# Cross attention 1 unrolled by 128-row tiles, and three divisions of softmax handed to GpSimd

## The chip, the cores and the metric

The kernel runs on one core of a Trainium2 chip. The metric is device time in microseconds for one execution. TensorE (PE in the profile) multiplies matrices, VectorE (DVE), ScalarE (ACT) and GpSimd (POOL) work elementwise, and SyncE (SP) issues the DMAs. TensorE writes only PSUM, here cut into eight banks of 128 partitions by 512 floats. Each engine carries out its own instructions in order and meets the others at semaphores.

## The reference

Two decoder layers run on x of shape (8, 512, 256), in float32. Each layer adds to x a causal or plain self-attention (16 heads of 16), then a cross attention to 64 context rows per batch, then a feed-forward part. The part that is rewritten is the cross attention of layer 1, with 16 heads of 64:

```python
def _L1_xattn_ref(queries, keys, values, indicators, Wq, Wk, Wv, Wo):
    Q = (queries @ Wq).reshape(b, nq, H, HD).transpose(0, 2, 1, 3)
    K = (keys @ Wk).reshape(b, s, H, HD).transpose(0, 2, 1, 3)
    V = (values @ Wv).reshape(b, s, H, HD).transpose(0, 2, 1, 3)
    probs = softmax(Q K^T / sqrt(HD)) * indicators[:, None, None, :]
    ctx = (probs @ V).transpose(0, 2, 1, 3).reshape(b, nq, H * HD)
    return ctx @ Wo
```

`queries` is the layer-normed x, `keys` and `values` are both the context (64 rows of 256 per batch).

## The kernel before, in words

The stages follow each other with a barrier between them: self-attention a0, cross attention x0 (layer 0), self-attention a1 (inside the feed-forward block of layer 0), routing and experts, self-attention a2, cross attention x1 (layer 1), and the last feed-forward part.

**Cross attention 1** (`gated_cross_attention`, lines 1341 to 1616). The weights are folded: for each batch WK = Wq K^T (per head) and VW = V Wo (with the gate), so that a tile of 128 rows needs only scores = rows times WK, softmax, a transpose of the probabilities, and output = probabilities times VW. One "turn" of a loop works on three batches at once: the back half (transposes L1470 and output L1486) of one batch, the scores (L1477) of the next, and the front (context L1493, row transposes L219, keys and values L1501, folds of K L1508 and of V L1515) of the one after that. `schedule` (L1368) writes out the order, the same on every engine, and deals the steps in turn onto three PSUM units of two banks each. The first two and the last two turns are written out, the six between them are a loop over pairs. In a turn VectorE finds the row maximum (L1601), subtracts it (L1603), sums (L1566) and inverts (L1568), masks K and V into block-diagonal form (L1587), copies the V fold out of PSUM (L1595), normalizes the next rows (L196) and adds the output to x (L1612, once per batch). ScalarE does the exponential (L1542) and the copies of transposes (L1536), rows (L1551) and K folds (L1555). GpSimd scales the probabilities (L1426). All four weights, 1 MB each, must be in before the stage starts (L257), and a batch's 64 context rows are loaded after that (L1409).

**Cross attention 0** (`cross_attention`, lines 951 to 1337) is written out for 32 tiles of 128 rows, without a loop. `plan` (L998) makes one list of steps that every engine walks through. Scores use PSUM units 0 and 1 in turn; everything else is a `side` step that uses units 2 and 3 in turn, and waits until the reader of the step two places before it on the same unit is done. In the order of a batch, tile 0 has the sides turn, rows, out; tile 1 turn, queries; tile 2 turn, context, keys; tile 3 mix, turn, values. `apply` (ScalarE, L1230: the layer norm of the batch two ahead) follows the keys at tile 2.

**Self-attentions** (`attention`, lines 300 to 947), also written out from one list. A step handles a group of four heads and one block of 128 keys: exponentials (ScalarE L807), maxima for a later group (VectorE L888), then the product with V (L745) two steps late. Once in four steps `norm` on VectorE transposes the product (L895), inverts the sums (L897), multiplies (L898, into `joined`) and, every second time, transposes back (L903, into `OT`). The V projection is taken out of PSUM by VectorE with its bias (L918). `sides` (L424) places projections and outputs among the steps; they use PSUM banks 6 and 7, as the product with V does.

Of the kernel before, what the change touches and what calls it, by code (L numbers as in the profile page):

```python
# [37 lines left out]
P = 128  # L38
# [77 lines left out]
SEMS = """weights_loaded x_loaded stats_ready rstd_ready xn_ready xT_ready xnT_ready qk_ready hi_ready v_ready v_done  # L116
max_done exp_done pv_ready ot_done out_ready x_done dve_link pool_link const_ready ctx_loaded ctxT_ready
ctxT_done kT_ready kbd_done q_done s_ready shift_done xexp_done p_done pT_ready pT_done hid_ready gate_done
h_done lg_ready lg_done route_a route_b route_c route_d scatter_done xl_loaded0 xl_loaded1 xh_whole w_loaded0
w_loaded1 y_done y_stored xh_stored out_stored w_used slots_ready split_done xl_free ctx_free y_free w_pe  # L120
w_act w_dve xh_ready rs_ready wk_ready wk_done vw_ready vw_half vw_whole xs_free xs_loaded0 xs_loaded1
v_loaded0 v_loaded1 v_free s_read""".split()
# [4 lines left out]
ones_ready bias_loaded kept_out stats_ready rstd_ready apply_done bias_in add_done out_ready x_done dve_link pool_link""".split()  # L127
# [3 lines left out]
pT_done mix_ready mix_done out_ready x_done zero_in dve_link pool_link""".split()  # L131


def bass_decoder(nc, a, out):
    ctx = ExitStack()
    with ctx:
# [163 lines left out]
        def attention(tag, wqk_d, wv_d, wo_d, causal, alibi=False, qk_bias_d=None, v_bias_d=None, o_bias_d=None,  # L300
# [4 lines left out]
            with st:  # L305
# [4 lines left out]
                v_bias = sb(st, tag + "v_bias", [P, D])  # L310
# [16 lines left out]
                joined = sb(st, tag + "joined", [P, S])  # L327
# [68 lines left out]
                def plan():  # L396
# [26 lines left out]
                    for b in range(B):  # L423
                        sides = {}  # L424
                        if b + 1 < B:
                            sides[1, 2] = ("v", b + 1, 0)
                            sides[1, 3] = ("v", b + 1, 1)
                        if b:
                            sides[0, 3] = ("out", b - 1, 0)
                            sides[1, 1] = ("out", b - 1, 1)  # L430
# [10 lines left out]
                        for g in range(4):  # L441
                            for kt in range(QT):
# [33 lines left out]
                    step("norm", B - 1, 3)  # L476
                    side(6, "out", B - 1, 0)
# [12 lines left out]
                with nc.Block() as block:  # L490
                    @block.sync
                    def _(sp):
# [4 lines left out]
                        if qk_bias_d is not None:  # L497
                            n += load(sp, qk_bias[:], qk_bias_d)
                            n += load(sp, v_bias[:], broadcast_rows(v_bias_d, D))
# [73 lines left out]
                    def _(pool):  # L573
# [9 lines left out]
                        if qk_bias_d is None:  # L583
                            nc.gpsimd.memset(qk_bias[:], 0.0)
# [1835 lines left out]
```

## Time and profile before

| | |
|---|---|
| median of 3 runs | 3180.89 us (3178.75 to 3181.65) |
| profiled execution | 3179.72 us, its span 3178.1 us |
| PE busy | 2802.9 us, 88% of the span |
| DVE busy | 1700.6 us, 54% |
| ACT busy | 1041.5 us, 33% |
| POOL busy | 522.5 us, 16% |
| stage a0, x0, a1 | 0 to 482, 482 to 718, 718 to 1297 us |
| stage a2, x1 | 1968 to 2452, 2452 to 2891 us |

Busy time of an engine is the union of its instructions. A share says little by itself: each stage has its own limit. The rows below name, for an instruction, how long its engine sat idle before it and which instruction of another engine ended that.

### The profile page before, as it was taken

What the parts mean: (1) busy time and instruction counts of PE and PEld (TensorE: products, weight loads), DVE (VectorE), ACT (ScalarE), POOL (GpSimd) and SP (SyncE); (2) the same over time, 40 slices, a digit from 0 to 9 for tenths busy, and PEclk for the clock granted to TensorE, in tenths of its full rate; (3) what the DMA queues carried; (4) which work ended last, traced back from release to release, by engine and by line L of the source; (5) the groups of instructions that cost most, each with busy time, mean ns of one, the idle gap of its engine ahead of it and who ended that gap; (6) DMA issues with size and microseconds to landing.
All of it is one profiled execution on the core that took longest, in us unless ns stands there. A gap on an engine that the chain in (4) does not pass through costs nothing. (4 is left out here: it accounts for less than half of the span.)

```text
span 3178.1 us, 39705 instructions
## 1 busy us (share of the span) xinstructions
PE 2802.9 (88%) x15460; PEld 1673.1 (53%) x15460; DVE 1700.6 (54%) x2787; ACT 1041.5 (33%) x1360; POOL 522.5 (16%) x632
## 2 busy tenths in 40 slices
PE   7999997885899889699989996899998799996999
PEld 3445444552232223366678885455554677774555
DVE  5777775766888888333101111677776355542232
ACT  2434444541555555212122221344443122221110
POOL 2223224432221110002100001201000121110000
PEclk8999998996999999799999998899999799998999
DMA  6234222101111111210065554525241000000000
GB/s 98 35 49 53 30 27 68 45 1 45 49 45 35 34 40 36 100 43 32 21 199 186 180 178 119 70 34 68 35 54 47 12 3 1 2 0 30 20 13 20
DMA packets 152148, 171.16 MB, mean 54 GB/s; under 512 B 24876, under 2 KB 138668, under 8 KB 151980
## 3 DMA queue, kind: packets, MB, share of 16 engines
q1 hardware_dynamic: 147016, 154.54, 21.4%
q0 software_dynamic: 4992, 14.69, 1.6%
q8 instruction: 95, 1.56, 0.2%
q14 instruction: 45, 0.37, 0.0%
HBM read 88.69 MB, written 25.17 MB: 36 GB/s over the span
## 5 line engine op out<-in xcount | busy, mean ns | idle before, releaser
L888 DVE TENSOR_REDUCE a1Mx<-ps 128x2 f32<-128x1024 f32 x256 | 306.1, 1214 | 32.1 <-PE ps L722 28.9
L807 ACT ACTIVATE a1Pt<-ps 128x1024 f32<-128x1024 f32 x256 | 257.1, 1022 | 200.8 <-PE ps L700 200.3
L888 DVE TENSOR_REDUCE a2Mx<-ps 128x4 f32<-128x512 f32 (+2 forms) x192 | 196.7, 1040 | 53.2 <-PE ps L682 53.1
L888 DVE TENSOR_REDUCE a0Mx<-ps 128x4 f32<-128x512 f32 (+2 forms) x192 | 196.9, 1041 | 51.8 <-PE ps L682 50.6
L807 ACT ACTIVATE a0Pt<-ps 128x1024 f32<-128x1024 f32 (+1 forms) x192 | 164.1, 880 | 168.1 <-PE ps L705 166.5
L807 ACT ACTIVATE a2Pt<-ps 128x1024 f32<-128x1024 f32 (+1 forms) x192 | 164.1, 880 | 162.2 <-PE ps L682 162.2
L2109 PE MATMUL ps<-e_w,e_hT 128*128 128x256 f32 x768 | 172.2, 382 | 12.3 <-ACT e_hT L2136 12.3
L2136 ACT ACTIVATE e_hT<-ps,e_b 128x256 f32<-128x256 f32 x192 | 80.5, 470 | 300.9 <-PE ps L2100 300.9
L682 PE MATMUL ps<-mask_q,identb 128*128 128x128 bf16 (+2 forms) x704 | 175.8, 250 | 0.0
L2100 PE MATMUL ps<-e_xsT,e_w 128*128 128x256 f32 x768 | 171.4, 382 | 3.0 <-DMA e_w<-L_ffn_W 3.0
L2109 PEld LDWEIGHTS ps<-e_w,e_hT 128*128 128x128 f32 x768 | 144.0, 190 | 36.7 <-ACT e_hT L2136 18.1
L2100 PEld LDWEIGHTS ps<-e_xsT,e_w 128*128 128x128 f32 x768 | 147.1, 192 | 23.6 <-issue 3.4
L745 PE MATMUL ps<-a1Pt,a1V 128*32 128x512 f32 x1024 | 138.1, 612 | 12.3 <-DVE a1kept L940 5.8
L656 POOL TENSOR_SCALAR_AFFINE_SELECT a0Pt<-a0Pt 128x512 f32<-128x512 f32 x128 | 80.9, 635 | 311.1 <-ACT a0Pt L807 310.3
L727 PE MATMUL ps<-a0K,a0Q 65*128 65x384 f16 (+3 forms) x512 | 119.2, 313 | 11.2 <-DVE a0Mx L888 11.1
L696 PE MATMUL ps<-a1Q,a1K 64*128 64x512 f16 x512 | 100.8, 390 | 24.9 <-DVE a1Mx L888 22.8
L1477 PE MATMUL ps<-x1WK,x1rowsT 128*128 128x512 f32 x256 | 114.6, 601 | 7.6 <-DVE read_mark L1607 6.2
L727 PE MATMUL ps<-a2K,a2Q 68*128 68x384 f16 (+3 forms) x512 | 114.3, 304 | 7.4 <-DVE a2Mx L888 7.1
L1795 PE MATMUL ps<-m_XT,m_w 128*128 (+1 forms) x256 | 116.4, 610 | 1.1 <-PEq L85 1.1
L1804 PE MATMUL ps<-m_w,m_hT 128*128 128x256 f32 x512 | 112.5, 380 | 4.6 <-ACT m_hT L1833 3.1
L722 PE MATMUL ps<-a1K,a1Q 64*128 64x512 f16 x512 | 99.4, 388 | 18.2 <-ACT a1Pt L807 14.1
L1486 PE MATMUL ps<-x1VW,x1PT 128*128 128x256 f32 x512 | 112.5, 380 | 1.1 <-ACT x1PT L1536 1.1
(290 smaller groups left out, 5100.5 us busy)
## 6 DMA issues: line engine op xcount, KB each, us to landing
e_w<-L_ffn_W SPq DMA_DIRECT2D x48, 1024.0 KB, 7.6
a0Q<-a0parts SPq DMA_DIRECT2D x64, 128.0 KB, 4.1
a0K<-a0parts SPq DMA_DIRECT2D x64, 128.0 KB, 5.9
a1Q<-a1parts SPq DMA_DIRECT2D x128, 64.0 KB, 2.6
a1K<-a1parts SPq DMA_DIRECT2D x128, 64.0 KB, 2.6
a2Q<-a2parts SPq DMA_DIRECT2D x64, 128.0 KB, 4.0
a2K<-a2parts SPq DMA_DIRECT2D x64, 128.0 KB, 5.8
sorted_rows<-x0zeros SPq DMA_DIRECT2D x8, 768.0 KB, 3.9
```

The source lines that it names most:

```text
L682: return nc.tensor.matmul(ps[:, k, 0:n].rearrange("p (h w) -> p h w", w=w)[:, :, at:at + P], identb[:], mask[:].rearrange("p (o n) -> p o ...
L696: nc.tensor.matmul(ps[:, 2 * bank + i, :], Ks[b % 2][rows, 2 * g + j // 2, kt * P:(kt + 1) * P], Qs[b % 2][rows, 2 * g + j // 2, :], start ...
L727: last = nc.tensor.matmul(ps[:, k, o:o + w], Qs[b % 2][0:R_MAX, h, qt * P:(qt + 1) * P], Ks[b % 2][0:R_MAX, h, 0:w], start=(o == 0), stop= ...
L745: last = nc.tensor.matmul(ps[32 * j:32 * j + 32, 6 + g % 2, q0[kt]:S], V[b % 2][:, kt, 4 * g + j, :], Pt[n % 3][:, j, 0:S - q0[kt]], start ...
L807: nc.scalar.activation(to[:, hs[0]:hs[-1] + 1, 0:w], unit_view(bank, len(hs), w), ACT.Exp, scale=1.0 / math.sqrt(HD)).then_inc(A["exp_done ...
L888: nc.vector.reduce_max(cols, unit_view(bank, len(hs), w), AX.X).then_inc(A["max_done"], 1)
L1477: last = nc.tensor.matmul(unit(u)[:, n * 512:(n + 1) * 512], rowsT[par][:, k, i * P:(i + 1) * P], WK[par][:, k, n * 512:(n + 1) * 512], st ...
L1486: last = nc.tensor.matmul(unit(u)[:, t * D:(t + 1) * D], PT[:, c, t * P:(t + 1) * P], VW[1 - par][:, c, :], start=(c == 0), stop=(c == NC ...
L1795: last = nc.tensor.matmul(unit(u)[:, j * S:(j + 1) * S], w1[:, k, c * P:(c + 1) * P], XT[:, bass.ds(b, 1), k, :].rearrange("p o n -> p (o ...
L1804: last = nc.tensor.matmul(unit(u)[:, t * D:(t + 1) * D], hT[:, c, t * P:(t + 1) * P], w2[:, c, :], start=(c == 0), stop=(c == NH - 1))
L2100: last = nc.tensor.matmul(unit(u)[:, q * MT_ROWS:(q + 1) * MT_ROWS], w1[par][:, k, c * P:(c + 1) * P], xsT[:, k, :], start=(k == 0), stop= ...
L2109: last = nc.tensor.matmul(unit(u)[:, t * D:(t + 1) * D], hT[:, c, t * P:(t + 1) * P], w2[par][:, c, :], start=(c == 0), stop=(c == NH - 1))
```

## The change

Cross attention 1 is written out by tiles of 128 rows in the manner of cross attention 0 (one list of steps, scores on PSUM units 0 and 1, sides on units 2 and 3). The context rows of two batches are transposed together, so that keys and values are made for two batches by the same number of matmuls, with 128 columns in place of 64. Keys are no longer masked: each K fold is two matmuls with 64 rows of contraction, one on the upper and one on the lower half of the partitions, into different banks. ScalarE takes the layer norm of rows (as `apply`), the copy of keys and the gated copy of the V fold; VectorE keeps the copy of values. Only Wk and Wq^T are awaited at the start. In cross attention 0 the context step moves from tile 2 to tile 1, ahead of the queries, and mix from the head of tile 3 to the end of tile 2. In the self-attentions the multiplication of `norm` goes to GpSimd, which also adds the bias of V (softmax rows sum to one, so the bias can be added after); the transpose back becomes a step `final`, two steps later; the copy of V goes to ScalarE, without bias, and moves from group 1 to group 0; the output moves within group 1; `joined` is doubled, and the bias of V is loaded by four DMAs of 32 partitions.

```diff
 # attention: plan
-                            sides[1, 2] = ("v", b + 1, 0)
-                            sides[1, 3] = ("v", b + 1, 1)
+                            sides[0, 2] = ("v", b + 1, 0)
+                            sides[0, 3] = ("v", b + 1, 1)
                         if b:
-                            sides[0, 3] = ("out", b - 1, 0)
-                            sides[1, 1] = ("out", b - 1, 1)
+                            sides[1, 1] = ("out", b - 1, 0)
+                            sides[1, 2] = ("out", b - 1, 1)
...
+                                if kt == 3 and g in (0, 2) and (b or g):
+                                    step("final", b - (g == 0), int(g == 0))
 # attention: GpSimd
+                            elif kind == "norm":
...
+                                pool.wait_ge(A["recip_ready"], n)
+                                last = nc.gpsimd.tensor_tensor(
+                                    out=half, in0=blocks[:, :, 0:HD],
+                                    in1=rr.rearrange("p (n o) -> p n o", o=1).broadcast_to([P, S // 32, HD]), op=ALU.mult)
+                                if v_bias_d is not None:
...
+                                    last = nc.gpsimd.tensor_tensor(
+                                        out=half, in0=half,
+                                        in1=v_bias[:, g, :].rearrange("p (o c) -> p o c", o=1).broadcast_to([P, S // 32, HD]),
+                                        op=ALU.add)
+                                last.then_inc(A["joined_ready"], 1)
 # attention: VectorE
+                                nc.vector.reciprocal(rr, blocks[:, :, HD]).then_inc(A["recip_ready"], 1)
+                            elif kind == "final":
+                                b, i = arg
+                                dve.wait_ge(A["joined_ready"], 2 * n)
+                                nc.vector.transpose(OT[:, i, :], joined[i][:]).then_inc(A["ot_done"], 1)
 # cross attention 0: plan
                             elif t == 1:
+                                side("context", b + 1)
                                 side("queries", b + 1)
                             elif t == 2:
-                                side("context", b + 1)
                                 side("keys", b + 1)
...
+                        if t == 2 and 0 <= b - 1 < B:
+                            side("mix", b - 1)
+                        if b + 1 < B and t == 3:
+                            side("values", b + 1)
 # cross attention 1: plan
+                    step("stats", 0)
+                    step("apply", 0)
+                    side("context", 0)
+                    side("rows", 0)
+                    step("stats", 1)
+                    side("keys", 0)
+                    step("apply", 1)
+                    for i in range(4):
+                        side("fold_k", 0, i)
+                    side("values", 0)
+                    for n in range(4 * B + 4):
+                        b, t = n // 4, n % 4
+                        front = b // 2 + 1
+                        if b < B:
+                            step("scores", b, t, unit_no=n % 2)
+                        if b < B and t == 1 and b + 2 < B:
+                            step("stats", b + 2)
+                        if 0 <= n - 3 < 4 * B:
+                            side("turn", (n - 3) // 4, (n - 3) % 4)
+                        if t == 0 and b + 1 < B:
+                            side("rows", b + 1)
+                        if b < B and t in (1, 2):
+                            side("fold_v", b, t - 1)
+                        if 2 * front < B and b < B:
+                            if b % 2 == 0 and t == 1:
+                                side("context", front)
+                                side("keys", front)
+                            elif b % 2 == 0 and t >= 2:
+                                side("fold_k", front, t - 2)
+                            elif b % 2 == 1 and t <= 1:
+                                side("fold_k", front, t + 2)
+                            elif b % 2 == 1 and t == 3:
+                                side("values", front)
+                        if t == 2 and b + 2 < B:
+                            step("apply", b + 2)
+                        if 0 <= n - 4 < 4 * B:
+                            side("out", (n - 4) // 4, (n - 4) % 4)
 # cross attention 1: TensorE
+                                for c in range(NC // 2):
+                                    for e in range(2):
+                                        rows = slice(XHD * e, XHD * e + XHD)
+                                        chunk = (NC // 2) * (i % 2) + c
+                                        last = nc.tensor.matmul(unit(u)[:, e * 512 + c * P:e * 512 + (c + 1) * P],
+                                                                wqT[rows, chunk, (i // 2) * P:(i // 2 + 1) * P],
+                                                                Kp[rows, chunk, :], start=True, stop=True)
...
+                                        last = nc.tensor.matmul(
+                                            unit(u)[:, m * 512:(m + 1) * 512], rowsT[b % 2][:, k, t * P:(t + 1) * P],
+                                            WK[b // 2 % 2][:, k, m * 8:(m + 1) * 8, b % 2, :],
+                                            start=(k == 0), stop=(k == DC - 1))
 # cross attention 1: ScalarE
+                            elif kind == "turn":
+                                act.wait_ge(C["pT_ready"], n)
+                                nc.scalar.activation(PT[n % 2][:].rearrange("p c n -> p (c n)"), unit(u), ACT.Copy)\
+                                    .then_inc(C["pT_done"], 1)
+                                if waiting:
+                                    exp_of(waiting.pop())
```

## Rows read from the trace of the kernel before

**Rows 1.** Stretches: length, busy time and instructions of PE, PEld, DVE, ACT, POOL; clock, DMA.
```profile
718.00:1297.00 579.00, 484.13 (x3040) 159.90 (x3040) 454.99 (x640) 286.45 (x304) 97.38 (x125) 0.95 0.12 40
...
2452.00:2891.00 439.00, 393.78 (x2000) 308.38 (x2000) 205.33 (x312) 90.18 (x96) 70.72 (x48) 0.93 0.03 11
```

**Rows 2.** The same view, one turn of cross attention 1's loop.
```profile
2584.00:2633.00 49.00, 46.91 (x252) 36.45 (x253) 25.81 (x39) 11.13 (x12) 8.84 (x6) 1.00 0.01 2
```

**Rows 3.** Groups by line, six turns of x1: PE busy us, mean ns, idle before.
```profile
L1486 PE MATMUL ps<-x1VW,x1PT 128*128 128x256 f32 x384 | 84.5, 381 | 0.0
L1477 PE MATMUL ps<-x1WK,x1rowsT 128*128 128x512 f32 x192 | 84.4, 592 | 0.0
L1470 PE MATMUL ps<-ident,x1Pq 128*128 128x128 f32 x192 | 25.5, 298 | 10.5 <-PEq L85 10.5
L1508 PE MATMUL ps<-x1Kd,x1wqT 128*128 128x128 f32 x192 | 22.7, 277 | 0.0
L1501 PE MATMUL ps<-x1ctxT,x1wv 128*128 128x64 f32 x192 | 22.4, 275 | 0.0
...
L1515 PE MATMUL ps<-x1wo,x1Vd 128*128 128x256 f32 x96 | 21.7, 379 | 0.0
```

**Rows 4.** Timeline of x1 (start, us, instruction, idle before): maximum and exponential.
```profile
2591.15 1.22 DVE L1601 TENSOR_REDUCE x1top<-ps 128x16 f32<-128x1024 f32 x1 [7.58 <-PE ps L1477]
...
2593.67 1.06 ACT L1542 ACTIVATE x1Pq<-x1Pq 128x1024 f32<-128x1024 f32 x1 [4.80 <-DVE x1Pq L1603]
```

**Rows 5.** Timeline: first and last work of x1, and the next stage's loads.
```profile
2467.08 1.38 DVE L196 TENSOR_SCALAR xn<-X,mv,rstd 128x256 f32<-128x256 f32 x4 [13.22 <-SPq L257]
...
2496.61 3.70 PE L1477 MATMUL ps<-x1WK,x1rowsT 128*128 128x512 f32 x8 [1.38 <-DVE x1VW L1595]
...
2888.49 1.22 DVE L1612 TENSOR_TENSOR X<-X,ps 128x1024 f32<-128x1024 f32 x1 [19.64 <-PE ps L1486]
2891.26 0.37 SPq L246 DMA_DIRECT2D f_wi<-w_gate  x1
...
2899.85 0.96 DVE L2294 TENSOR_SCALAR f_wg<-f_wi 128x1536 f32<-128x1536 int32 x1 [10.13 <-SPq L257]
```

**Rows 6.** Timeline of TensorE in a1: matmuls on 64 rows, then on 32 columns.
```profile
958.38 0.38 PE L700 MATMUL ps<-a1max_rows,a1all_max 64*128 64x512 f16 x2
...
958.60 0.38 PE L722 MATMUL ps<-a1K,a1Q 64*128 64x512 f16 x2
...
958.91 1.06 PE L745 MATMUL ps<-a1Pt,a1V 128*32 128x512 f32 x8
```

**Rows 7.** Timeline of x0, from the queries of one batch to its values.
```profile
557.07 3.60 PE L1164 MATMUL ps<-xnT,x0wq 128*128 128x512 f32 x8
557.27 1.02 ACT L1253 ACTIVATE x0PT<-ps 128x1024 f32<-128x1024 f32 x1 [3.87 <-PE ps L1184]
...
566.33 1.10 PE L1142 MATMUL ps<-x0ctxT,x0wk 128*128 128x64 f32 x8 [2.85 <-ACT x0ctxT L1234]
...
570.33 2.08 ACT L1230 ACTIVATE xn<-X,x0neg_mean,rstd 128x256 f32<-128x256 f32 x4 [4.06 <-POOL x0neg_mean L1095]
...
572.31 1.00 ACT L1259 ACTIVATE x0OT<-ps 128x1024 f32<-128x1024 f32 x1
...
573.37 1.13 PE L1148 MATMUL ps<-x0wv,x0ctxT 128*128 128x256 f32 x4 [1.28 <-ACT x0OT L1259]
```

**Rows 8.** Groups by line in a1: VectorE's multiplication and its copy of V.
```profile
L898 DVE TENSOR_TENSOR a1joined<-a1turned,a1recip 128x256 f32<-128x256 f32 x32 | 14.6, 457 | 1.1
...
L918 DVE TENSOR_TENSOR a1V<-ps,a1v_bias 128x512 f32<-128x512 f32 x16 | 11.0, 690 | 9.6 <-PE ps L777 9.6
```

**Rows 9.** Waits of TensorE by stage (a0, a1, a2): us in total, times, longest.
```profile
PE ps L727 <- DVE a0Mx L888: 11.1, 11, 1.6
...
PE ps L696 <- DVE a1Mx L888: 22.8, 34, 1.4
...
PE ps L727 <- DVE a2Mx L888: 7.1, 10, 1.1
```

More of the change, by code:

```diff
@@ L1015, in plan @@
                             step("stats", b + 2)
-                        if t == 3 and 0 <= b - 1 < B:
-                            side("mix", b - 1)
                         if 0 <= n - 3 < 4 * B:
@@ L1364, in gated_cross_attention @@
-                top = [sb(st, f"x1top{i}", [P, QT, H]) for i in range(2)]
-                rs = [sb(st, f"x1rs{i}", [P, QT, H]) for i in range(2)]
-                PT = sb(st, "x1PT", [P, NC, S])
-                def schedule(back, mid, front):
-                    order = [("turn", t) for t in range(QT)] + [("scores", 0), ("stats", 0), ("scores", 1), ("apply", 0)]
-                    order += [("scores", 2), ("context", 0), ("output", 0), ("scores", 3), ("sums", QT - 1), ("rows", 0)]
-                    order += [("keys", 0), ("values", 0), ("fold_k", 0), ("fold_k", 1), ("fold_v", 0), ("fold_v", 1)]
-                    n, steps = 0, []
-                    for kind, arg in order:
-                        if (back if kind in ("turn", "output") else mid if kind in ("scores", "sums") else front):
-                            steps.append((kind, arg, n % 3))
-                        n += kind not in ("stats", "sums", "apply")
-                    return steps
@@ new lines, in gated_cross_attention, with step, side @@
+                top = sb(st, "x1top", [P, QT, H])
+                rs = sb(st, "x1rs", [P, QT, H])
+                PT = [sb(st, f"x1PT{i}", [P, NC, P]) for i in range(2)]
+                steps = []
+                count = {}
+                def step(kind, *arg, unit_no=None):
+                    count[kind] = count.get(kind, 0) + 1
+                    steps.append((kind, arg, count[kind], unit_no))
+                shared = {"at": 0}
+                def side(kind, *arg):
+                    step(kind, *arg, unit_no=2 + shared["at"] % 2)
+                    shared["at"] += 1
@@ L1432, in _, with link @@
-                        turns(pool, turn)
+                        for i in range(2):
+                            last = nc.gpsimd.memset(Vd[i][:], 0.0)
+                        last.then_inc(C["consts_ready"], 1)
+                        pool.wait_ge(C["consts_ready"], 1)
+                        at = {"link": 0}
+                        def link(last):
+                            last.then_inc(C["pool_link"], 1)
+                            at["link"] += 1
+                            pool.wait_ge(C["pool_link"], at["link"])
```

486 lines of the change are left out of this document (247 added, 239 removed).

## The prediction

> **What bounds the kernel now.** I read the table of stretches by stage first, to see which engine has no room in which stage; then, inside a stage, the groups by line for prices, the waits for the owner of each gap, and the timeline for the order of one turn. In x1 the reader is to see TensorE at 394 of 439 us with VectorE under half [rows 1]; a turn of its loop takes 49.0 us, of which TensorE works 46.9, so 2.1 are lost where the loop jumps back (the transposes' idle time, released by PE's own queue: 10.5 us in six turns) [rows 2, 3]. x1 is thus bound by TensorE's work, and by its seams. a1 is another case: TensorE 484 and VectorE 455 of 579 us [rows 1], each waiting for the other in turn. x0 is bound by a chain that runs through all engines once per batch [rows 7], below.
>
> **x1, the work.** Six turns give per batch: output 14.1, scores 14.1, turn 4.25, K fold 3.8, values 3.7 (the keys are the same matmuls with another weight: 3.7), V fold 3.6 [rows 3]; the rows' transposes and the context add 1.4. That is 48.7 against 46.9 busy, since groups overlap at their seams; I use 0.96 of each: per tile of 128 rows scores 3.4, output 3.4, turn 1.0, rows 1.0, half a V fold 1.75; keys or values 3.6.
>
> Keys and values: a record with 64 columns takes as long (22.4 us for 192) as a K fold's with 128 (22.7 for 192) [rows 3], so making two batches at once costs what one cost. Two batches save 3.6 + 3.6 = 7.2 us. K folds: 32 matmuls on half the rows in place of 32 on all. In a1, two 64-row matmuls of 512 columns, on different halves, follow two others after 0.22 us [rows 6], what one alone takes at that width (512 columns, 2.4 GHz). So halves run side by side, and a quarter of the folds of two batches takes 0.95 instead of 1.8; if they did not, 1.8. The trace has no float32 pair on two halves; these are the two ends, and I take 0.95, the nearest row's behaviour.
>
> The Trainium skill (TensorEngine Tiling (Array Packing), Key Properties) speaks against the small tiles: changing the tiling mode drains TensorE. The trace agrees, and shows the price: from a 64-row matmul to a 32-column one it is 0.31 us from start to start, where within the mode it is 0.22 [rows 6]. 16 fold steps with two changes at 0.09 would add 2.9 us; by that rule the sum below would be 3 us higher were those steps not waiting for ScalarE anyway.
>
> **x1, the waits that are added.** Each side step waits for the reader of the one two places back, and ScalarE now does nearly all reading. From the end of a tile's scores, VectorE starts after 0.2 (as a reader does at 557.07 to 557.27 [rows 7]), and the exponential starts 2.5 after that [rows 4]: 2.7. From the end of a turn's transposes, their copy is done 1.2 later and TensorE goes on at 1.3 (557.07 to 558.29) [rows 7]. Count from the end of the turn, which is 1.0 after the scores: turn copied 1.2; exponential 1.7 to 2.75; then the V fold's copy (or the rows') to 3.8, release at 3.9; then, where there is one, the context's copy, release at 4.3. TensorE by then has done less, and stands. The steps, scores + turn + (time until out or keys may start) + rest:
> - even batch: tile 0: 3.4+1.0+1.3+3.4 = 9.1 (out waits for the turn's copy); tile 1: 3.4+1.0+4.3+3.6+3.4 = 15.7 (keys wait for the context behind the V fold's copy); tile 2: 3.4+1.0+3.9+3.4 = 11.7; tile 3: 9.1.
> - odd batch: 11.7, 11.7, then 3.4+1.0+1.75+3.4 = 9.55, then with values 3.4+1.0+3.6+3.4 = 11.4.
>
> A pair takes 90.0 us, 45.0 per batch, where a turn took 49.0. Work alone would be 41; 4 per batch are new waits behind ScalarE. This is why the small tiles hardly matter: with 1.8 per fold step, TensorE arrives later at the same releases, and the pair grows by under 1 us.
>
> The last two batches have no front: 9.1+9.55+9.55+7.8 = 36 and 7.8+9.55+9.55+7.8 = 34.7. The tail (three turns with outputs, and one output) costs 16.6, what the first three tiles lack. Sum 3 x 90.0 + 36 + 34.7 + 1 (last addition) = 342 from first scores to end. Before it was 2889.7 - 2496.6 = 393 [rows 5]. Gain 51.
>
> **x1, the start.** Before, the weights were in at 2467.1 [rows 5], 15 us after the stage began. Half of the weights and the context are 2.2 MB; the next stage's three loads of 0.79 MB each were issued from 2891.3 and usable at 2899.85 [rows 5], so 8.4 us, 6.6 earlier. From there to the first scores it was 29.5. The first V fold (3.6) no longer lies there, nor the context load behind the weights; but two rounds of `apply` (2.1 each [rows 7]) and two more copies by ScalarE do. I take 24.5, between 21 and 29.5. The wait for Wv and Wo is covered by keys and folds. Gain 6.6 + 5 = 11.6. Together x1 goes from 438 to 375: -62, with -45 to -72 as ends.
>
> **x0, the moved steps.** Keys lose their wait for the context (2.85 per batch), but values wait for the copy of mix, and that copy stands on ScalarE behind `apply`, which itself waits 4.06 us for GpSimd's norm, itself behind that tile's scaling [rows 7]. All three stay in that order, so tile 2 to values still takes 12.9 us, and the wait only moves. What is new is at tile 1: the context takes the unit that the queries had, and the queries get that of the turn just before them, so they wait for its copy: 558.4 instead of 557.07, 1.3 us [rows 7]. Seven batches: +9. Nothing hides it, since ScalarE's chain starts from tile 2's scores. Ends -3 (if the chain shortens after all) and +20 (if the longer single idle stretch, over 4 us where two shorter ones were, lowers the granted clock).
>
> **Self-attentions.** VectorE loses per batch four multiplications (0.46) and two copies of V (0.69, and 0.6 of standing before each) [rows 8]: 4.4 us per batch of a1. How much reaches the end is bounded by TensorE's waits for VectorE's maxima: 22.8 in a1, 11.1 in a0, 7.1 in a2, all stage [rows 9]. ScalarE gets the V copies, and their standing, ahead of exponentials that TensorE needs. I take about half: a1 -11, a0 -5, a2 -4. GpSimd's multiplication is not in this trace in that shape; between VectorE's 0.46 and, with the bias added as a second one, twice a quarter of a 128x1024 scaling (six GpSimd instructions of a turn, four of them such, take 8.84 us [rows 2], so at most 2.2 each), it is 0.5 to 1.1, and two steps of over 3 us lie before `final`, so it costs only at the three tails, +0.5 each. Four bias loads in place of one delay a0's start by some 1.5. Sum -18; ends -50 (all of TensorE's waits for VectorE, of which these rows are the largest) and +10.
>
> **Sum.** -62 + 9 - 18 = -71; against the profiled execution, 3179.7, that is 3109. The median of the runs shown, 3180.9, lies 1.2 above it, so I say 3110.
>
> **Rivals.**
> 1. *VectorE's relief passes through whole* in the self-attentions: -50 instead of -18, giving 3078. For it: in a1 TensorE and VectorE take turns. Against: part of the waits on banks 6 and 7 stays where it is, and ScalarE inherits the V copies.
> 2. *ScalarE becomes the seam*: self-attentions gain nothing, x0 costs 20, x1 gains only 50: 3150. For it: every wait I found in the new x1 and x0 ends at a ScalarE copy. Against: it is busy 90 of 439 us in x1 [rows 1].
> 3. *Slower: strided reading of WK.* The scores' moving operand now comes in runs of 64 floats with gaps of the same length. If TensorE read it at half speed, scores would cost 14.1 more per batch, 113 us, giving 3180 - 71 + 113 = 3222. It decides from a slowdown of 1.63 times. No float32 row reads so; nothing in the trace speaks for it.
> 4. *The 64-row pairs don't overlap*: not what the change says, yet under 5 us by the step count, so inside the forecast.
>
> **How the numbers follow.** Forecast 0.60 (its own range 3090 to 3135), rival 1 0.14, rival 2 0.20, rival 3 0.04, 0.02 for what I don't see. 8 in 10 lie between 3070 and 3150. Two executions of this kernel can be told apart from about 0.2%, 6 us: faster 0.94, same 0.02, slower 0.04.
>
> **What would show it.** Period of two batches in x1 about 90 us, with idle time of TensorE before keys and output released by ScalarE's x1VW, x1ctxT and x1PT; records of the K fold starting in pairs; score records still 0.43 us apart; x0's queries idle 1.3 us behind x0PT, and values still behind x0OT; in a1 fewer waits for a1Mx. It is wrong if scores take longer per record, if x0 gets shorter, or if the self-attentions move by more than 50 us together.

## The result

The changed kernel takes 3095.2 us (median of four runs, 3087.8 to 3097.8), beside 3180.8 for the kernel before in the same session: a ratio of 0.9726, 95% interval 0.9711 to 0.9742. That is 86 us less; 3110 was forecast, with 3070 to 3150 as range. The profiled execution took 3097.8 us, with a span of 3096.0.

A stage's length is read from the timeline of SyncE's queue: each stage begins with its first loads (columns: start, length, engine, line, transfer). In the changed kernel:

```profile
472.55 1.19 SPq L1063 DMA_DIRECT2D x0ctx<-ctx  x2
...
2433.53 0.38 SPq L1450 DMA_DIRECT2D x1ctx<-ctx  x1
...
2807.79 0.38 SPq L243 DMA_DIRECT2D f_wi<-w_gate  x1
```

The same queue gives the stages of every other run:

| kernel | time, us | ratio to before, 95% | a0 | x0 | a1 to experts | a2 | x1 |
|---|---|---|---|---|---|---|---|
| before | 3180.8 | | 481.6 | 238.0 | 1248.8 | 483.6 | 439.3 |
| after | 3095.2 | 0.9711 to 0.9742 | 472.6 | 249.9 | 1233.7 | 477.4 | 374.3 |
| x0old | 3079.1 | 0.9669 to 0.9712 | 464.6 | 238.5 | 1235.2 | 473.3 | 371.6 |
| x0_apply_late | 3072.3 | 0.9648 to 0.9695 | 460.5 | 229.0 | 1234.1 | 474.2 | 374.7 |
| folds_by_half | 3087.3 | 0.9686 to 0.9723 | 467.8 | 252.7 | 1232.5 | 474.5 | 375.4 |
| vfold_on_vector | 3109.5 | 0.9754 to 0.9804 | 464.9 | 250.0 | 1233.3 | 477.6 | 394.5 |
| x1_third_unit | 3076.9 | 0.9653 to 0.9685 | 473.0 | 249.7 | 1233.3 | 473.4 | 363.6 |
| x1_alone | 3118.4 | 0.9785 to 0.9833 | 475.5 | 240.8 | 1252.3 | 483.1 | 373.7 |
| v_on_vector | 3090.6 | 0.9702 to 0.9742 | 466.6 | 250.0 | 1233.6 | 479.1 | 373.7 |
| norm_on_vector | 3120.3 | 0.9793 to 0.9826 | 486.6 | 250.1 | 1243.5 | 477.3 | 377.9 |
| norm_on_vector_no_bias | 3087.7 | 0.9684 to 0.9729 | 457.3 | 250.0 | 1236.6 | 480.2 | 373.3 |
| v_and_norm_on_vector_no_bias | 3085.3 | 0.9675 to 0.9715 | 457.2 | 253.5 | 1239.2 | 474.0 | 371.6 |
| old_order_no_bias | 3124.3 | 0.9795 to 0.9842 | 474.5 | 253.2 | 1249.8 | 483.3 | 373.6 |
| third_units_and_late_apply | 3047.4 | 0.9556 to 0.9592 | 464.2 | 227.0 | 1235.4 | 476.7 | 354.9 |

The names are those of the runs told below. The times are medians of 4 or 5 runs, and each ratio is to the kernel before in the same session (3179.3 to 3182.7 us); the stages are those of one profiled execution each. Seven of these kernels have the same self-attentions as the changed one: their a0 lies between 460.5 and 473.0, their a2 between 473.3 and 477.6, their stretch from a1 to the experts between 1232.5 and 1235.4. So much a stage differs by itself; a0 is the least certain. Its seven values fall into two groups by the clock that TensorE was granted between 60 and 120 us: 460.5 to 464.9 us at 0.94 or 0.95, and 467.8 to 473.0 us at 0.78 or 0.79.

**x1** gives 65 us. By stretch (length; busy time and instructions of PE, PEld, DVE, ACT, POOL; granted clock; DMA share, GB/s), a1 and x1 as in [rows 1], then two short stretches at the start of two groups of keys:

```profile
722.00:1284.00 562.00, 479.53 (x3040) 160.37 (x3040) 429.14 (x592) 294.74 (x320) 140.01 (x189) 0.95 0.13 41
2434.00:2808.00 374.00, 341.22 (x1736) 254.28 (x1736) 159.70 (x240) 126.14 (x144) 75.44 (x66) 0.97 0.04 13
2474.76:2477.00 2.24, 2.24 (x10) 2.24 (x11) 0.63 (x5) 0.00 (x0) 0.97 (x1) 0.50 0.00 0
2644.50:2647.00 2.50, 2.42 (x13) 2.42 (x14) 0.71 (x6) 0.02 (x1) 1.05 (x1) 0.59 0.02 7
```

TensorE's work in x1 falls from 394 to 341 us, and 33 us of idle time are left, 12 of them in the stage's first 28 us. By line (PE busy us, mean ns, idle before and who ended it), beside [rows 3], which covered six turns of eight:

```profile
L1593 PE MATMUL ps<-x1VW,x1PT 128*128 128x256 f32 x512 | 116.7, 381 | 11.6 <-ACT x1VW L1648 5.3 <-ACT x1rowsT L1631 4.6 <-ACT x1PT L1652 1.0
L1573 PE MATMUL ps<-x1WK,x1rowsT 128*128 128x512 f32 x256 | 115.3, 593 | 0.0
L1530 PE MATMUL ps<-x1ctxT,x1wk 128*128 128x128 f32 x128 | 20.3, 334 | 7.2 <-ACT x1ctxT L1626 7.2
L1542 PE MATMUL ps<-x1Kp,x1wqT 64*128 64x128 f32 x256 | 18.1, 283 | 2.5 <-ACT x1Kp L1635 1.1 <-ACT x1WK L1640 0.8 <-ACT x1PT L1652 0.5
L1530 PE MATMUL ps<-x1ctxT,x1wv 128*128 128x128 f32 x128 | 15.0, 276 | 0.3 <-ACT x1WK L1640 0.3
```

Scores cost per record what they did, 593 ns beside 592. The 10.5 us at the loop's jump are gone, and three waits for ScalarE have come: x1VW 5.3, x1rowsT 4.6, x1ctxT 7.2. The timeline of TensorE shows where they stand, here a turn with a K fold behind it, an odd batch's tile 0 (without its turn and rows), and the next even batch's tile 1:

```profile
2576.57 1.04 PE L1584 MATMUL ps<-ident,x1Pq 128*128 128x128 f32 x8
2577.53 1.16 PE L1542 MATMUL ps<-x1Kp,x1wqT 64*128 64x128 f32 x16
...
2582.34 3.60 PE L1573 MATMUL ps<-x1WK,x1rowsT 128*128 128x512 f32 x8
...
2587.92 1.16 PE L1542 MATMUL ps<-x1Kp,x1wqT 64*128 64x128 f32 x16 [0.24 <-ACT x1PT L1652]
2590.60 3.69 PE L1593 MATMUL ps<-x1VW,x1PT 128*128 128x256 f32 x16 [1.52 <-ACT x1rowsT L1631]
2594.13 3.60 PE L1573 MATMUL ps<-x1WK,x1rowsT 128*128 128x512 f32 x8
...
2636.04 3.60 PE L1573 MATMUL ps<-x1WK,x1rowsT 128*128 128x512 f32 x8
2639.47 1.04 PE L1584 MATMUL ps<-ident,x1Pq 128*128 128x128 f32 x8
2640.35 1.89 PE L1554 MATMUL ps<-x1wo,x1Vd 128*128 128x256 f32 x8
...
2644.58 5.47 PE L1530 MATMUL ps<-x1ctxT,x1wk 128*128 128x128 f32 x32 [2.12 <-ACT x1ctxT L1626]
2653.34 3.60 PE L1573 MATMUL ps<-x1WK,x1rowsT 128*128 128x512 f32 x8
```

Tile 0 takes 11.8 us from scores to scores, tile 1 17.3. In tile 1 the keys stand 2.12 us behind x1ctxT, and then take 5.47 us, where the values, the same number of matmuls, take 3.74: in the 2.5 us behind the standing the granted clock is 0.59. Keys are made three times among the tiles, and this is the third. The first time, after a standing of 2.99 us, the granted clock is 0.50, TensorE's lower level (1.2 of 2.4 GHz). The second time it stays at 1.00 in the 2.5 us from 2554.10, after the same standing of 2.12 us, and the keys take 3.84 us:

```profile
2554.12 3.84 PE L1530 MATMUL ps<-x1ctxT,x1wk 128*128 128x128 f32 x32 [2.12 <-ACT x1ctxT L1626]
```

That tile 1 takes 15.7 us from scores to scores (2545.59 to 2561.25).

**x0** loses 12 us. Its timeline, answering [rows 7]:

```profile
562.78 2.07 ACT L1248 ACTIVATE xn<-X,x0neg_mean,rstd 128x256 f32<-128x256 f32 x4 [4.33 <-POOL x0neg_mean L1113]
564.76 1.00 ACT L1277 ACTIVATE x0OT<-ps 128x1024 f32<-128x1024 f32 x1
565.81 1.68 PE L1166 MATMUL ps<-x0wv,x0ctxT 128*128 128x256 f32 x4 [4.18 <-ACT x0OT L1277]
567.28 3.07 PE L1192 MATMUL ps<-x0Kd,x0qT 128*128 128x512 f32 x4
579.92 3.67 PE L1182 MATMUL ps<-xnT,x0wq 128*128 128x512 f32 x8 [0.98 <-ACT x0PT L1271]
```

The two standings of 2.85 and 1.28 have become one of 4.18 ahead of the values, still behind the copy of mix that stands behind `apply`; the values and the scores behind it take 1.68 and 3.07 us instead of 1.13 and 1.88; and the queries stand 0.98 behind x0PT.

**Self-attentions** give 30 us in this profile. TensorE's waits for the maxima (us in total, times, longest), answering [rows 9], and one in a1 for a DMA that has grown:

```profile
PE ps L748 <- DVE a0Mx L917: 1.0, 2, 0.5
...
PE ps L717 <- DMA a1max_rows<-a1mx: 9.0, 7, 3.3
PE ps L717 <- DVE a1Mx L917: 6.1, 14, 1.1
...
PE ps L748 <- DVE a2Mx L917: 0.9, 2, 0.5
```

11.1 has become 1.0, 22.8 has become 6.1, and 7.1 has become 0.9; the wait for the row maxima's DMA in a1, 1.4 before, is now 9.0.

### The profile page after: what moved, and what is told of

It is laid out like the page before. It is cut to its first block and busy times, and to the rows that moved or that the text cites. A ratio compares the mean times of both kernels' runs of the same rounds, so it can differ in the third digit from the quotient of the medians.

```text
span 3096.0 us, 39081 instructions
## 1 busy us (share of the span) xinstructions
PE 2753.5 (89%) x15196; PEld 1625.5 (53%) x15196; DVE 1572.3 (51%) x2571; ACT 1102.4 (36%) x1456; POOL 629.5 (20%) x809
## 5 line engine op out<-in xcount | busy, mean ns | idle before, releaser
L1493 POOL TENSOR_TENSOR x1Pq<-x1Pq,x1rs 128x1024 f32<-128x1024 f32 x32 | 60.8, 1901 | 273.9 <-DVE x1rs L1673 273.9
```

## The experiments

Theory: x1 gained by less work of TensorE, and what is left there are waits behind ScalarE; x0 lost by its new order; the self-attentions gained because VectorE has less to do. The rivals stand with each run.

**1. Does the sum split by parts?** x1_alone: the kernel before, with `gated_cross_attention` alone from the changed one.

> The kernel before with cross attention 1 alone rewritten; self-attentions and x0 as before. Theory: the parts add up: x1 374 us against 439, everything else as before (a0 481, x0 238, a1 to experts 1249, a2 484): 3181 - 65 = 3115. Rival: part of x1's gain, or of the self-attentions', comes from how the stages follow each other; then the stages differ from these by more than 3 us.

Measured 3118.4 us, x1 373.7, a1 to experts 1252.3, a2 483.1, x0 240.8, a0 475.5. x1's gain, 65.6 us, is its own and the same as in the whole change. Among the stages that were not touched, a1 to the experts (+3.5) and a0 (-6.1) differ by more than the 3 us that the rival named. Their code is unchanged, so this is put down to their spread; in the sum it cancels.

**2. x0's order.** x0old:

```diff
-                            elif t == 1: side("context"), side("queries")
-                            elif t == 2: side("keys"), ctx_load, apply, side("mix", b - 1)
-                            else: side("values")
+                            elif t == 1: side("queries")
+                            elif t == 2: side("context"), side("keys"), ctx_load, apply
+                            else: side("mix", b - 1), turn, side("values")
```

> The changed kernel with only x0's old order of steps put back (context and keys at tile 2, mix at the head of tile 3). Theory: the new order alone made x0 longer (249.9 us against 238.0), through one standing of TensorE of 4.2 us per batch in place of two shorter ones, a later x0PT copy ahead of the queries (1.0 each), and the lower clock behind the long standing. So x0 goes back to 238 +- 1, its granted clock from 0.93 to 0.96, and the kernel to about 3083. Rival: x0's loss comes from what surrounds it (the state in which a0 leaves the clock); then x0 stays at 248 to 250 and the time at 3095.

x0 went back to 238.5 us: the order alone cost it 11.5. The granted clock of the stage came back from 0.93 to 0.95.

x0_apply_late keeps the new order and moves `apply` behind `mix`:

```diff
                                 side("keys", b + 1)
                                 if b + 2 < B:
                                     step("ctx_load", b + 2)
-                                    step("apply", b + 2)
                         if t == 2 and 0 <= b - 1 < B:
                             side("mix", b - 1)
+                        if b + 2 < B and t == 2:
+                            step("apply", b + 2)
```

> The changed kernel with x0's `apply` one step later in every engine's order, behind `mix` instead of ahead of it. Theory: the values wait only because the copy of mix stands on ScalarE behind `apply`, which waits for GpSimd. With the copy ahead, the 16.7 us of four batches (4.2 each, seven times: 29 us) go, and nothing else is as late, since `apply` is not needed before the rows of the next tile 0: x0 falls from 250 to 225-230 and its clock rises to 0.96 or more; the time falls to about 3072. Rival: whatever stands behind `apply` becomes the wait (the copy of tile 3's turn, then its exponential): x0 stays within 5 us of 250.

x0 fell to 229.0 us. Its timeline shows the copy of mix ahead of `apply`, the values with no standing and in 1.03 us, and what is late next, tile 0's turn behind the copy of tile 3's, which now stands behind `apply`:

```profile
569.10 1.03 ACT L1278 ACTIVATE x0OT<-ps 128x1024 f32<-128x1024 f32 x1 [0.45 <-PE ps L1211]
571.67 1.03 PE L1167 MATMUL ps<-x0wv,x0ctxT 128*128 128x256 f32 x4
572.98 2.08 ACT L1249 ACTIVATE xn<-X,x0neg_mean,rstd 128x256 f32<-128x256 f32 x4 [2.86 <-POOL x0neg_mean L1114]
576.11 1.06 PE L1203 MATMUL ps<-ident,x0Pq 128*128 128x128 f32 x8 [1.70 <-ACT x0PT L1272]
```

So the new order was not bad in itself: with `apply` one step later it beats the old one by 9 us, and the changed kernel by 21.

**3. Do the 64-row folds overlap, and does it matter?** folds_by_half:

```diff
-                                for c in range(NC // 2):
-                                    for e in range(2):
+                                for e in range(2):
+                                    for c in range(NC // 2):
```

> The changed kernel with the K fold's 64-row matmuls in the order of all of the upper half, then all of the lower half, so that no two neighbours lie on different halves. Theory: a fold step's 16 records then take 1.9 us (16 x 0.118, as before the change) instead of 1.1, but TensorE arrives at the same releases, so only the four steps of the start count: x1 grows by 3 to 5 us of 373.8. Rival: TensorE's work bounds x1, all 16 steps count: +13 us. Second rival: halves did not overlap anyway: records and stage unchanged.

The odd batch's tile 0 again, in this kernel:

```profile
2577.02 3.60 PE L1573 MATMUL ps<-x1WK,x1rowsT 128*128 128x512 f32 x8
2582.61 1.71 PE L1542 MATMUL ps<-x1Kp,x1wqT 64*128 64x128 f32 x16 [0.24 <-ACT x1PT L1652]
2585.29 3.69 PE L1593 MATMUL ps<-x1VW,x1PT 128*128 128x256 f32 x16 [0.97 <-ACT x1rowsT L1631]
2588.82 3.60 PE L1573 MATMUL ps<-x1WK,x1rowsT 128*128 128x512 f32 x8
```

A fold step takes 1.71 us in place of 1.16, so neighbours on two halves did run side by side. The output's standing behind x1rowsT shrinks from 1.52 to 0.97 by just that, and the tile takes 11.80 us, as before. x1 is 375.4, among the 371.6 to 377.9 of the same code elsewhere in the table: the gain of the paired folds is spent in waits. The 3 to 5 us that the fold steps at the start were expected to cost do not stand out of that spread.

**4. Is ScalarE the seam?** vfold_on_vector:

```diff
-                                nc.scalar.activation(VW[b % 2][...], unit(u), ACT.Copy, scale=side_gate[:, b:b + 1])
+                                nc.vector.tensor_scalar(VW[b % 2][...], unit(u), side_gate[:, b:b + 1], None, ALU.mult)
```

> The changed kernel with x1's copy of the V fold (a scaling by the gate, 128x1024) on VectorE instead of ScalarE. Theory: x1's remaining losses are waits behind ScalarE (TensorE waits 7.2 us for x1ctxT, 5.3 for x1VW, 4.6 for x1rowsT), and VectorE is busy 160 of 374 us; the x1VW waits go and the keys' wait shortens by one copy: x1 loses 5 to 10 us (364 to 369), and the time falls to about 3088. Rival: the releases are set by the chain from scores to exponential, the wait is renamed, and x1 stays at 372 to 375.

The theory fell: x1 became 20 us longer. The timeline of an odd tile 1 shows why (VectorE's steps, then TensorE's output):

```profile
2601.08 1.22 DVE L1696 TENSOR_REDUCE x1top<-ps 128x16 f32<-128x1024 f32 x1 [3.01 <-PE ps L1573]
2603.48 1.21 DVE L1665 TENSOR_REDUCE x1rs<-x1Pq 128x16 f32<-128x1024 f32 x1
2606.57 1.25 DVE L1709 TENSOR_SCALAR x1VW<-ps,x1side 128x1024 f32<-128x1024 f32 x1
2607.97 6.39 PE L1593 MATMUL ps<-x1VW,x1PT 128*128 128x256 f32 x16 [3.22 <-DVE x1VW L1709]
```

The copy itself costs little more than on ScalarE (1.25, beside 1.10), but on VectorE it stands behind the sums of the tile before and, in tile 1, the statistics of another batch; it starts 5.5 us after the maximum began. The output stands 3.22 us and then takes 6.39 us instead of 3.69. In the whole stage TensorE waits 25.9 us for x1VW, 13.2 of them ahead of the keys, where the changed kernel waits 12.5 us for x1VW and x1ctxT together; and its work takes 348 us instead of 341, at a granted clock of 0.95 instead of 0.97. An engine that is busy 160 of 374 us can still be late at this place.

x1_third_unit leaves every operation on its engine and changes where side steps write. While a tile's sides run, the unit of the next scores lies idle; the second side of each tile gets it. In tile 1 of even batches the context's transposes also move ahead of the V fold:

```diff
+                        shared["here"], shared["idle"] = 0, (n + 1) % 2      # per tile
                 def side(kind, *arg):
-                    step(kind, *arg, unit_no=2 + shared["at"] % 2)
-                    shared["at"] += 1
+                    shared["here"] += 1
+                    if shared["here"] == 2:
+                        step(kind, *arg, unit_no=shared["idle"])
+                    else:
+                        step(kind, *arg, unit_no=2 + shared["at"] % 2)
+                        shared["at"] += 1
...
+                        if 2 * front < B and b < B and b % 2 == 0 and t == 1:
+                            side("context", front)
                         if b < B and t in (1, 2):
                             side("fold_v", b, t - 1)
...
-                                side("context", front)
                                 side("keys", front)
```

> The changed kernel with x1's second side step of each tile in the scores' unit that lies idle until the next scores (three units in turn for the side steps, not two); at tile 1 of even batches the context's transposes stand ahead of the V fold. Nothing else moves, ScalarE copies the same tiles. Theory: TensorE waits in x1 because a side step needs the PSUM unit of the one two places back; with a third unit the waits for x1VW (5.3 us) and x1rowsT (4.6) go and that for x1ctxT (7.2) falls to about 3, with it the half-clock keys behind it: x1 from 374 to 358-364, the time to about 3083. Rival: ScalarE's queue itself is the seam; the waits come back under x1PT or x1ctxT and x1 stays within 3 us of 374.

x1 is 363.6 us, 3076.9 for the whole. The waits for x1VW and x1rowsT have left the table of waits; the keys stand 1.99, 1.11 and 1.12 us and take 3.84 us each time. What is new stands in the first tiles, which have no output behind the K fold: scores wait for its copy, twice. The waits of TensorE in x1 (us in total, times, longest):

```profile
PE ps L1579 <- ACT x1WK L1646: 5.5, 2, 2.8
PE ps L1536 <- ACT x1ctxT L1632: 4.2, 3, 2.0
```

and the keys in the timeline, answering those of 2644.58 above:

```profile
2635.36 3.84 PE L1536 MATMUL ps<-x1ctxT,x1wk 128*128 128x128 f32 x32 [1.12 <-ACT x1ctxT L1632]
```

ScalarE's copies are the same in number and length; that the waits for x1VW and x1rowsT go shows that the two units in turn made them. The keys' wait for x1ctxT met two changes, the third unit and the earlier context, and the run does not tell them apart.

**5. What gained in the self-attentions?** Two runs put one of the moved operations back on VectorE. v_on_vector:

```diff
-                                nc.scalar.activation(V[b % 2][...], ps[:, bank, :]..., ACT.Copy)
+                                nc.vector.tensor_copy(V[b % 2][...], ps[:, bank, :]...)
```

> The changed kernel with the self-attentions' copy of V back on VectorE (a plain copy; the multiplication stays on GpSimd). Theory A: each us taken from VectorE counts alike; V's copies are 1.4 us of work and up to 1.2 of standing of the 4.4 per batch that left it, so somewhat over half of a gain comes back: the stretch from a1 to the experts from 1233.7 to 1240-1243, TensorE's wait for a1Mx from 6 to 13-16 us, a2 from 474-477 to 478-480. Theory B (rival): the multiplications, which stand between a transpose and the next maximum four times per batch, brought all of it: a1 and a2 move by less than 2 us. Both give a time between 3095 and 3112.

a1 to experts 1233.6, the time 3090.6: V's copy on ScalarE gained nothing (a2's 479.1 is 1.5 above the same code's longest).

norm_on_vector (multiplication and addition of V's bias on VectorE instead of GpSimd):

> The changed kernel with the self-attentions' multiplication (and, in a0 and a1, the addition of V's bias behind it) back on VectorE, V's copy left on ScalarE. Theory A: four multiplications per batch (0.46 each) and in a0 and a1 four additions of about the same length stand on VectorE again: a2, which has no bias, loses 2 to 4 us, the stretch from a1 to the experts 10 to 15, all through waits for the maxima. Theory B (rival): V's copies were what cost, and VectorE has room for the rest: a1 and a2 move by less than 2 us.

It cost 25 us: 10 from a1 to the experts, 14 to 26 in a0 (by the spread of a0; 14 to 19 beside the three profiles whose granted clock between 60 and 120 us was like its own, 0.79), and nothing beyond the spread in a2, which has no bias. The by-line view of a1 shows both operations at the same price:

```profile
L909 DVE TENSOR_TENSOR a1joined<-a1turned,a1recip 128x256 f32<-128x256 f32 x32 | 14.7, 458 | 1.1
L916 DVE TENSOR_TENSOR a1joined<-a1joined,a1v_bias 128x256 f32<-128x256 f32 x32 | 13.8, 430 | 1.2
```

That a2 did not move spoke against the multiplication, but did not settle it. So the same without the addition, norm_on_vector_no_bias:

> As norm_on_vector (the self-attentions' multiplication back on VectorE), but V's bias is not added at all in a0 and a1, so that VectorE has the four multiplications per batch and nothing else more than in the changed kernel. Theory A: the four multiplications (0.46 each, 15 us of VectorE in a1) are what the change gained from; the stretch from a1 to the experts goes from 1233.7 to 1238-1243, a0 by 5 us or more. Theory B: the 10 us that norm_on_vector lost in a1 came from the additions behind them; here a1 and a0 stay within 2 us of the changed kernel.

and with V's copy back on VectorE as well, v_and_norm_on_vector_no_bias, which gives VectorE the work it had before the change:

> Both the multiplication and V's copy back on VectorE, V's bias left out in a0 and a1: VectorE has the work that it had before the change, in the new order of steps (V's copy at tiles 2 and 3 of the first group, output and last transpose one step later). Theory A: the share of work decides; the stages go back to before: a1 to experts 1247-1250, a2 483, a0 near 480. Theory B (rival): the new order brought a part; then a1 stays at 1240 or less and a2 at 478 or less.

Neither became slower than the changed kernel: 3087.7 and 3085.3 us. With VectorE's load as before, a1 to experts is 1239.2 and a2 474.0, where before had 1248.8 and 483.6; a0 is 457.2, with norm_on_vector_no_bias's 457.3 the shortest of all. In norm_on_vector_no_bias a1 to the experts is 1236.6, 7 us less than with the additions: VectorE had room for nearly all of the multiplication, 0.46 us a group, but not for another 0.43 behind it. Less work of VectorE is thus not what the self-attentions gained from, except for some 5 us in a1 (in the changed kernel 1233.7). What remained was the order of their steps; old_order_no_bias puts it back on top:

```diff
-                            sides[0, 2] = ("v", b + 1, 0)
-                            sides[0, 3] = ("v", b + 1, 1)
+                            sides[1, 2] = ("v", b + 1, 0)
+                            sides[1, 3] = ("v", b + 1, 1)
-                            sides[1, 1] = ("out", b - 1, 0)
-                            sides[1, 2] = ("out", b - 1, 1)
+                            sides[0, 3] = ("out", b - 1, 0)
+                            sides[1, 1] = ("out", b - 1, 1)
                                     step("norm", late // 16, late // 4 % 4)
-                                if kt == 3 and g in (0, 2) and (b or g):
-                                    step("final", b - (g == 0), int(g == 0))
+                                    if late // 4 % 2:
+                                        step("final", late // 16, late // 4 % 4 // 2)
```

> As v_and_norm_on_vector_no_bias (the multiplication and V's copy on VectorE, V's bias left out in a0 and a1), with the old order of the self-attentions' steps as well: V's product at tiles 2 and 3 of the second group, the output at (0, 3) and (1, 1), the last transpose right behind the second multiplication. What is then left of the change in the self-attentions is the second `joined` buffer and the missing addition. Theory: the order of the steps brought the self-attentions' gain; TensorE's wait for a0Mx goes back from 2.3 to about 11 us, for a1Mx from 10 to 22, a0 to 470-482, the stretch from a1 to the experts to 1247-1252, a2 to 483; the time to 3110-3125. Rival: something else that the runs have in common with the changed kernel brought it (the second buffer, the loads at the start); then the stages stay at 457, 1239 and 474, the time at 3085.

3124.3 us, 39 more, 37 of it in the three self-attentions (a0 +17.3, a1 to experts +10.6, a2 +9.3). TensorE's waits for the maxima of a0 and a1 in the new order:

```profile
PE ps L727 <- DVE a0Mx L888: 2.3, 3, 1.3
...
PE ps L696 <- DVE a1Mx L888: 10.1, 18, 0.9
```

and in the old one:

```profile
PE ps L727 <- DVE a0Mx L888: 10.9, 10, 1.6
...
PE ps L696 <- DVE a1Mx L888: 21.7, 32, 1.4
```

With the same work on VectorE, only its place among the steps differs, and the waits for a0Mx are 2.3 or 10.9 us, those for a1Mx 10.1 or 21.7. In a0 the waits are half of the 17 us: TensorE's work takes 419.9 instead of 411.3 us, at a granted clock of 0.97 instead of 0.99. Which of the three moves (V's product a group earlier, the output a step later, the last transpose off the second multiplication) does it was not tried apart, and neither was the old order with less work on VectorE.

**6. A version that beats both.** third_units_and_late_apply: x1's third unit (in the first tiles for the context alone), a third unit for x0's context, keys and rows, and x0's `apply` behind tile 3's turn.

> The changed kernel with x1's third unit for side steps (from the first output on; in the first tiles only for the context), the same for x0's context, keys and rows, and x0's `apply` one more step later, behind tile 3's turn. By the waits that two earlier runs left: x0 loses per batch 1.0 ahead of the queries, 1.7 ahead of tile 0's turn and 0.3 ahead of the output, seven times 3.0 = 21 us of 229, so 208 to 213; x1 loses the 5.5 us ahead of the first scores and the half-clock scores behind them (3.5) of 363.6: 354 to 358. The kernel: 3095 - 39 - 18 = 3038 (3030 to 3050). Rival: TensorE is then continuously busy and VectorE or ScalarE in x0 (159 and 109 of 229 us) sets the period: x0 stays at 220 or more, 3050.

3047.4 us, 0.9574 of the kernel before (0.9556 to 0.9592) and 48 us below the changed one. x1 is 354.9, as expected. x0 missed: 227.0, not 208 to 213. The timeline shows two new waits of 1.3 us per batch in place of those removed:

```profile
573.46 1.98 PE L1196 MATMUL ps<-x0Kd,x0qT 128*128 128x512 f32 x4 [1.31 <-DVE x0Kd L1320]
581.08 1.09 PE L1178 MATMUL ps<-ident,xn 128*128 128x128 f32 x8 [1.30 <-ACT xn L1252]
```

The keys now lie in the unit that tile 3's scores take, and only mix (1.9 us) runs in between; and the rows come up to a later `apply`. As in x1's first tiles, the third unit pays only where enough other work of TensorE stands between the side step and the scores.

## Why the prediction was right, and where it was not

**Right in total, not in its parts.** Forecast -71, measured -82 between the two profiles. x1 -65 (forecast -62), x0 +12 (+9), self-attentions -30 (-18), the rest +1. That x0 came so near is luck, as two errors cancel in it; the -18 rests on a cause that the runs do not bear out.

**x1, the mechanism.** The waits stand where the step count put them: behind x1VW, x1rowsT, x1ctxT and x1PT. Steps: odd tile 0 11.8 (11.7 forecast), odd tile 1 11.9 (11.7), odd tile 2 9.5 (9.55), odd tile 3 11.3 (11.4), even tile 2 11.9 (11.7), even tile 3 9.2 (9.1). Even tile 1 took its 15.7 us where the keys ran at full clock, and 17.3 where they did not: the standing ahead of the keys was in the count, the half clock behind it (5.47 us for 3.74) was not. A pair is 90.5 us with the former (2545.59 to 2636.04) and 92.1 with the latter (2561.25 to 2653.34); 90.0 was forecast. The start made up for it: first scores 28.4 us into the stage (2461.9), not 33, so from there to the end 345 instead of 342. That the waits are ScalarE's, as the prediction has it, was only part of the cause: giving one of its copies to VectorE made it worse, and a third unit removed two of the three waits.

**x1, the 64-row folds.** Right on both counts: the halves run side by side (rival 4 falls), if at 1.16 us a step and not 0.95, and it does not matter for the time: unpaired, the tile's length is the same.

The Trainium skill (TensorEngine Tiling (Array Packing), Key Properties) has TensorE drain when the tiling mode changes. The trace is in line with that, at a small price: from the start of a tile's turn to a V fold on full rows it is 0.88 us (2639.47 to 2640.35), to a K fold on half rows 0.96 (2576.57 to 2577.53), so 0.08 for the change, hidden like the fold itself.

**x1, strided scores.** Rival 3 falls: 593 ns a record, as before.

**x0.** Right that the standings add up to what they were, that values still wait behind `apply`, and that queries wait for x0PT (0.98, forecast 1.3). The clock stood in the bounds as a +20 end, and it came: behind each of the five standings of 4.18 us the values and scores together take 1.5 to 1.7 us more than before. So a batch in the middle of the stage takes 30.47 us instead of 27.34 (between loads of the context), 3.1 more where 1.3 was forecast: 0.98 ahead of the queries, 0.36 ahead of mix, which now also waits for x0PT, and 1.7 by the clock. That the stage grew by 12, near the 9 forecast, and not by 17 is luck: the new order also gained 5 us at the start, where the second batch's values come 34.9 us into the stage instead of 39.9, and neither this nor the clock was in the sum.

**Self-attentions: the step that failed.** The prediction priced VectorE's relief (4.4 us per batch, "I take about half") and gave the new places of V's product, output and last transpose no price. The runs show the reverse. With VectorE's load put back, and V's bias left out (so that GpSimd adds nothing either), the kernel was not slower (3085.3 beside 3095.2); with the old order on top it lost 39 us. So -18 stood on the wrong cause in this kernel (what the relief would bring in the old order no run shows), and was too small: between the means of two profiles with the old self-attentions (before and x1_alone) and of the seven with the new ones the gain is 36. The waits that were named as its ceiling, for a0Mx, a1Mx and a2Mx, did fall, by 33 of their 41 us, of which the wait for the row maxima's DMA in a1 took 8 back.

**GpSimd's share.** Mis-sized, and harmless. By line in a1 (POOL):

```profile
L667 POOL TENSOR_TENSOR a1joined<-a1joined,a1v_bias 128x256 f32<-128x256 f32 x32 | 23.3, 729 | 2.9 <-POOL a1joined L660 0.4
...
L660 POOL TENSOR_TENSOR a1joined<-a1turned,a1recip 128x256 f32<-128x256 f32 x32 | 19.8, 619 | 293.9 <-DVE a1recip L927 293.9
```

0.62 for the multiplication and 0.73 for the addition are 1.35 us a group, where 0.5 to 1.1 was given for both; the steps in between hide nearly all of it (VectorE's last transposes stand 3.1 us behind it in the whole of a1). At the three tails TensorE's wait for OT went from 2.3 to 3.5, 3.4 and 2.6 us: +0.9 on average, +0.5 forecast.

**Rivals 1 and 2.** The -50 of rival 1 was not reached, and its reason, VectorE's relief, does not hold. Rival 2 (ScalarE the seam, self-attentions gaining nothing, x0 +20, x1 -50) was wrong in all three numbers.

## What to carry to other kernels

Where steps are dealt onto two buffers in turn, the wait at a step is for the reader of the one two places back: before moving that reader to another engine, look for a third buffer that is idle then, and check how much work stands before its owner wants it back. A moved step needs a price even if its work stays the same: here the order of three steps in a list was worth more than the work taken off the busiest elementwise engine. An engine that is busy less than half of a stage can still be late at one place, if the copy put on it stands behind two longer steps.

## What was not expected of the hardware

In x1 of the changed kernel the same steps, ending in the same standing of 2.12 us, came twice ahead of the keys: once TensorE went on at a granted clock of 1.00 and the keys took 3.84 us, once at 0.59 and they took 5.47. In x0 before the change the keys ran in 1.10 us behind a standing of 2.85 [rows 7], beside 1.00 without one in x0 after the change; but behind each of the five standings of 4.18 us the work was slowed. The length of a standing alone does not decide it; what does was not settled.
